# A fused mixture-of-experts kernel: TensorE's four blocks of a step in another order

**Trace summary.** The page is one execution under the profiler, slowest core; times in us unless marked ns, Lnnn a source line. Parts: engine busy times, 40 slices in busy tenths (PEclk is TensorE's granted clock), DMA queues, the critical chain, the costliest instruction groups (busy, mean ns, idle before and its releaser), DMA issues. The chain is left out here.

```text
span 92.8 us, 1822 instructions
## 1 busy us (share of the span) xinstructions
PE 78.3 (84%) x637; PEld 73.0 (79%) x637; DVE 72.3 (78%) x158; ACT 60.6 (65%) x118; POOL 55.5 (60%) x62
## 2 busy tenths in 40 slices
PE   0286958999999998999999999999999999998000
PEld 0033328999999997999999999999999989997000
DVE  2577026999999999699999999999999999985200
ACT  4429411775969796779787786969695949693000
POOL 6320877740400088888788888888888857163800
PEclk9999999999999999999999999999999999999985
DMA  1999667999999999999999999999311110101110
GB/s 22 382 427 424 251 207 171 382 394 488 424 420 327 295 426 420 427 403 426 410 417 420 420 408 410 424 421 362 133 57 51 60 50 7 51 0 50 57 53 0
DMA packets 4776, 25.46 MB, mean 274 GB/s; under 512 B 1012, under 2 KB 1014, under 8 KB 2656
## 3 DMA queue, kind: packets, MB, share of 16 engines
q1 hardware_dynamic: 2576, 18.88, 49.5%
q0 software_dynamic: 2048, 6.20, 19.0%
q10 hardware_dynamic: 144, 0.26, 0.9%
HBM read 23.34 MB, written 4.19 MB: 297 GB/s over the span
## 5 line engine op out<-in xcount | busy, mean ns | idle before, releaser
L525 PE MATMUL ps_h<-xkT,wt 128*128 128x128 f32 x256 | 31.6, 276 | 0.9 <-DVE xkT L397 0.4
L525 PEld LDWEIGHTS ps_h<-xkT,wt 128*128 128x128 f32 x256 | 30.2, 192 | 1.8 <-issue 1.0
L226 POOL DMA_INDIRECT out<-orow,scatter_idx x16 | 23.1, 1442 | 4.5 <-POOL orow L218 4.2
L211 POOL DMA_INDIRECT pair<-pairs,gather_idx x16 | 16.4, 1024 | 11.7 <-DVE gated L426 4.3
L418 DVE TENSOR_TENSOR w_lo<-wt,w_hi 128x1024 fp32r<-128x1024 f32 x16 | 20.7, 1294 | 2.0
L218 POOL TENSOR_TENSOR orow<-pair,gated 128x256 f32<-128x256 f32 x15 | 13.2, 877 | 13.5 <-DMA out<-x 7.9
L267 ACT ACTIVATE w_hi<-wt 128x1024 fp32r<-128x1024 f32 x16 | 16.7, 1047 | 0.0
L287 ACT ACTIVATE xrT_hi<-ps_tr 128x256 fp32r<-128x256 f32 x14 | 5.4, 385 | 11.0 <-DVE ps_tr L397 11.0
L564 PE MATMUL ps_y<-w_hi,hT_hi 128*128 128x256 f32 x64 | 11.5, 303 | 0.0
L413 DVE TENSOR_TENSOR hT_lo<-ps_h,hT_hi 128x512 fp32r<-128x512 f32 x16 | 10.9, 683 | 0.6 <-ACT hT_hi L281 0.6
L271 ACT ACTIVATE relu<-ps_h 128x512 f32<-128x512 f32 x16 | 9.6, 599 | 2.6 <-PE ps_h L525 1.8
(11 more groups left out here) (64 smaller groups left out, 92.1 us busy)
## 6 DMA issues: line engine op xcount, KB each, us to landing
wt<-weights SPq DMA_DIRECT2D x16, 1024.0 KB, 19.7
out<-x SPq DMA_DIRECT2D x4, 512.0 KB, 11.4
cst<-consts ACTq DMA_DIRECT2D x1, 258.0 KB, 2.8
pair<-pairs,gather_idx POOLq DMA_INDIRECT x16, 7.4
out<-orow,scatter_idx POOLq DMA_INDIRECT x16, 3.3
tok<-ids SPq DMA_DIRECT2D x1, 8.0 KB, 2.5
```

What stands on the lines that cost most here:

```text
L211: pool.indirect_dma_start(pair[e % PS][:, :], None, pairs, bass.IndirectOffsetOnAxis(ap=gather_idx[:, e:e + 1].bitcast(U32), axis=0), boun ...
L226: pool.indirect_dma_start(out_rows, bass.IndirectOffsetOnAxis(ap=scatter_idx[:, e:e + 1].bitcast(U32), axis=0), orow[e % OS][:, :], None, ...
L525: ins = nc.tensor.matmul(ps_h[e % 2][:, f * C:(f + 1) * C], w1[:, k, f * P:(f + 1) * P], xkT[e % 2][:, k * C:(k + 1) * C], start=(k == f = ...
```

**Old kernel.**

| | before |
|---|---|
| median of 3 runs | 95.65 us (95.13 to 95.78) |
| the profiled execution's own time | 94.67 us |
| its span, first to last instruction | 92.8 us |
| TensorE matmuls, busy | 78.3 us (84%) |
| VectorE busy | 72.3 us (78%) |
| ScalarE busy | 60.6 us (65%) |
| GpSimd busy | 55.5 us (60%) |
| mean granted TensorE clock | 0.984 |

**Reference program.**

```python
xprev = jnp.concatenate([shift_state[:, None, :], x[:, :-1]], axis=1)
dxprev = xprev - x
xk = x + dxprev * time_maa_k
xr = x + dxprev * time_maa_r
e_idx = token_ids.reshape(N).astype(jnp.int32) * HASH_PRIME % E
...
expert_in = buf[:E * C].reshape(E, C, D)                 # 16 x 128 x 256
h = jnp.square(jax.nn.relu(jnp.einsum('ecd,edf->ecf', expert_in, w_key)))   # first product, F = 512
expert_out = jnp.einsum('ecf,efd->ecd', h, w_value)      # second product
...
r = jax.nn.sigmoid(jnp.einsum('btd,ed->bte', xr, w_recept))   # receptance
return r * y                                             # and x + this
```

**Modification.** From step 1 on, the receptance of expert e + 1 is run at the end of the step, behind the first product of e + 2 and the transposes of e + 3, and not right behind the second product of e. Step 0 keeps its order. The lists of the other engines, the tiles and the semaphores stay as they are.

```diff
             for e in range(E):
                 second_product(e)
-                if e + 1 < E:
-                    receptance(e + 1)
+                if e == 0:
+                    receptance(1)
                 if e + 2 < E:
                     first_product(e + 2)
                 if e + 3 < E:
                     transpose(e + 3)
+                if 0 < e < E - 1:
+                    receptance(e + 1)
```

**Forecast.** TensorE was taken as the bound at 4.38 us a step, with the moved receptance closing a 5.2 us loop: 9.8 us over twelve steps, less 0.5, less 0.5, plus 0.7, about +9.4 us, so 105.0 us, range 102.5 to 107.0.

**After the run.** Slower: a run takes 11.9% more time than it did.

The changed kernel took 106.43 us (median of 4 runs, 105.32 to 106.99) against 95.52 us before (median of 4 runs). The ratio on record, taken over the runs in the fast state alone, is 1.119 with a 95% interval of 1.108 to 1.130; the two medians give 1.114. So the change made the kernel slower by 11 to 12%; between the medians it is 10.9 us.

What follows compares the result with a forecast made beforehand.

Steps and rivals of the forecast that it cites:

- a ring through ScalarE's list: In the steps: gate waits for the late receptance, holding up rectify, xT, xk and the next first product; TensorE idles about 0.8 us a step.
- the ring's sum: From one first product to the next: 5.2 us against 4.38, closing twelve times, 12 x 0.82 = 9.8 us.
- The first product until the transposes: First product's term on TensorE in the loop: 1.78 us.
- The receptance until its last end: Receptance's term on TensorE in the loop: 0.89 us, three pairs of 0.40, 0.24 apart.
- The way from the start of xk to the first product: Loop's last term, VectorE to TensorE: half of xk and a weight load, about 0.4 us.
- The gate: Gate's term on ScalarE in the loop: 0.38 us.
- waits of before that a slower step absorbs: Waits in the kernel before that the slower step would absorb: about 0.5 us taken off the loss.
- The receptance behind the last first product: At the end of the loop's steps, a receptance now behind the last first product: adds 0.7 us.
- The earlier first product of step 1: In step 1 the first product starts earlier: about 0.5 us taken off the loss.
- The way to no loss: If the gate's wait were hidden, TensorE's blocks would only be permuted: about 95.5 us; chance of within 1% 0.04.

**Why the prediction was nearly right.**

The forecast was 105.0 us with a range of 102.5 to 107.0; the kernel took 106.43 us. Its mechanism held; the length of the ring, on which most of the sum rests, was put too short.

**The main cause, as forecast.** The forecast was that the moved receptance closes a ring through ScalarE's list. It did. The receptance at the step's end makes its gate (the sigmoid on ScalarE) wait, and ScalarE takes its list in order, so the rectify of the first product and the copy xT of the next transposed tokens wait behind the gate though their own inputs are there. From xT VectorE makes xk, the input of the next first product on TensorE, behind which the next receptance stands. One round of this ring takes 5.36 us, a step of the kernel before took 4.38 us, and TensorE idled 0.75 us ahead of twelve first products. That it is the gate's place, and not the new order of TensorE by itself, is shown by the kernel with the changed order in which only the gate was moved behind rectify, xT and square: 95.26 us, as fast as before. With the gate moved behind the rectify alone the step took 4.87 us and the kernel 99.87 us; with the receptance put ahead of the transposes, 4.92 us and 100.93 us.

The Trainium skill, "TensorE: Matmul & The Clock Gate", section "Architectural detail: the array is 16× 32×32, not 1× 128×128", says that ScalarE and VectorE are strict first-in-first-out and that TensorE alone reorders, pulling weight loads ahead. By that rule the ready rectify cannot pass the waiting gate; the trace of the changed kernel agrees, with a rectify whose input was ready at 39.99 us and which ran at 41.46 us, right behind the gate.

**The step that was mis-sized: the ring's sum.** The forecast put one round at 5.2 us (its terms add up to 5.19) and the gain over 4.38 us at 0.82 us; the round measured 5.36 us, 0.98 us more than before. Three terms were small. The first product until the transposes took 1.86 us, not 1.78: its first matmul, after the wait, took 348 ns in the trace of the changed kernel and the others 275 ns, while the rows it was read from came out of a stream without gaps. The receptance until its last end took 41.14 - 40.18 = 0.96 us, not 0.89: behind the transposes its first pair took 0.49 us, not 0.40. The way from the start of xk to the first product took 0.50 us, not 0.4. The gate, the other way, started 0.04 us after the receptance's end and held the list for 0.28 us before the next operation started, together less than its 0.38. Twelve times the missing 0.16 us is 1.9 us.

**What made up for half of it.** The forecast also took off 0.5 us for waits of before that a slower step absorbs. The twelve steps of before took 53.54 us where 12 x 4.38 is 52.56, so there was 1.0 us to absorb, of which the trace lists 0.4 us as a wait for weights. The receptance behind the last first product was to cost 0.7 us at the end. It did push the second product of expert 14 back, from 1.70 to 2.57 us behind the last first product, but from there to the end the run was 0.66 us shorter, and 0.2 us remained; over half of the 0.66 us is GpSimd's last scatter, which started 1.15 us after the start of VectorE's last gating, and 1.53 us after it before the change. The earlier first product of step 1 gave 0.4 us, forecast 0.5. Put together: 12 x 0.98 - 1.0 - 0.4 + 0.2 = 10.6 us, where the forecast had +9.4 us (its terms as it prints them, 9.8 - 0.5 - 0.5 + 0.7, give 9.5). That the two errors of 0.5 us ran against the ring's 1.9 us is luck: nothing in the forecast foresaw their size.

**The way to no loss.** The forecast's counter-case was that the gate's wait would be hidden and the blocks only permuted, at about 95.5 us. In the changed kernel it was not hidden, but once the gate stands behind rectify, xT and square, the kernel takes 95.26 us.

**What to carry to other kernels.**

That an engine never idles does not mean that its order is free: moving a block later moves its readers, and on an engine that works through a list, all that stands behind the reader. Before moving a block, follow its result once round (reader, what stands behind the reader in that engine's list, what that feeds) back to the moved block's engine, and compare the sum of this ring with the step. If the ring is longer, move the reader in the other engine's list too: here that alone gave the whole loss back, though the new order was then worth nothing over the old (95.26 us, against 95.41 us for the old order with the gate moved in the same way). How far back it has to stand is not shown beyond the two places tried: behind the rectify was too near, behind the square was enough.

**What the runs showed that was not expected.**

The start differs between the profiled executions, ahead of the steps and of every changed instruction of TensorE. The first eight matmuls of the first expert's first product took 1.13 us in the profiled execution of before and 2.05 us in that of the changed kernel. It does not go by the change: with the receptance ahead of the transposes, or the gate behind the rectify alone, they took 1.13 us; with the gate behind the square, 2.04 us in the changed order and 2.05 us in the old one, and both of these kernels were as fast as before. One execution of each kernel was profiled, so whether one kernel can do both is not shown. The timeline of before, then of after:

```profile
14.30 1.13 PE L525 MATMUL ps_h<-xkT,wt 128*128 128x128 f32 x8 [0.43 <-DVE xkT L397]
```

```profile
14.64 2.05 PE L525 MATMUL ps_h<-xkT,wt 128*128 128x128 f32 x8 [0.22 <-DVE xkT L397]
```

The granted clock reads 1.00 of full speed in both stretches (14 to 16 us), so the profile does not say why; it stays open. The difference of 0.9 us is most of the 1.3 us by which the changed kernel's profiled execution entered the steps later, and a reason not to take a difference of two spans for that of two kernels.
